# A whole hybrid transformer layer on eight cores: half of one query rounding moves to VectorE, and the last expert stage gets another order of work

## Chip, cores and metric

The kernel runs on 8 NeuronCores of one Trainium2 chip. Every core runs the same program on its own sequence of 256 tokens, with no traffic between cores. The metric is the device time of one execution, in microseconds, of the slowest core.

## What is computed

For each sequence `x` (256 tokens, 128 features), four blocks, each on a normalised input and added to `x`:

```python
x = x + attn_a(layernorm(x))   # 16 heads of 64, one shared key/value head, l2-normed q and k, 2 null keys, causal with a free prefix of 64
x = x + ffn(layernorm(x))      # 8 experts, top 2, hidden 176, squared relu, plus a shared expert
x = x + attn_b(layernorm(x))   # one head of 128, causal
x = x + ffn(layernorm(x))      # the same feed-forward weights again
```

The feed-forward block, for normalised tokens `xf`:

```python
scores = sigmoid(xf @ gate_w.T)
_, sel = top_k(scores + expert_bias, 2)
h   = relu((xf * score) @ w_up[e].T) ** 2      # per chosen expert e, bf16 operands
out = h @ w_down[e].T                           # summed over the two chosen experts
out = out + relu(xf @ shared_w_up.T) ** 2 @ shared_w_down.T
```

## The kernel before

All work of a core is one hand-ordered program per engine, with semaphores between them; there are no loops at run time. The 256 tokens are two tiles of 128 (`TILES`, index `t`), the 16 heads are four quads of four (`QUADS`, index `g`). TensorE (PE) runs idle matmuls (`spin`, L880) where it would otherwise wait.

**Query quads (first attention).** A quad's queries are transposed by PE into a PSUM bank (`transpose_queries`, L909, 1 to 4 on semaphore `s_qT_psum`). They are kept in two parts: ScalarE (ACT) writes the rounded part with two copies of 64 partitions x 512 (`query_rounded`, L767, line L772, `s_q_hi`), and VectorE (DVE) writes the remainder with two subtractions (`query_rests`, L502, L507, `s_q_lo`), each of which waits for the copy of its own half. The scores (`sims`, L925) of a quad wait for `s_q_lo`. In PE's order `sims_of(0)`, `transpose_queries(1)`, `weigh(0)`, `sims_of(1)` follow each other (L1070 to L1073).

**First feed-forward block (`experts(0)`).** The gate logits give `centred` (DVE), a tanh per tile (ACT, L821), and from it the score per tile on GpSimd (POOL, L364), behind `rstd_half`, `rstd_neghalf` (L359) and `rstd2` (L360). DVE meanwhile finds the two best experts (L616 to L624) and joins both in `gate_w` (L628), which PE transposes in `spread` (L1129).

**Second attention.** `normed` of tile 0 is scaled by ACT (L838), that of tile 1 by DVE (L419). PE transposes tile 0 into `yb` and tile 1 into `ring[3]` (L1190), ACT copies the first (L840) and DVE the second (L665) into `tT`; key and query projections wait for both copies.

**Last feed-forward block (`experts_ungated`).** The experts' 176 hidden rows are cut into 11 chunks of 16 rows x 8 experts = 128 partitions, joined in six units (`BLOCK_UNITS`: five of two chunks, one of one). PE turns the centred tokens (L1236) into two banks; DVE rounds one of them to `xb` (L694, bf16), ACT copies the other to `tT` (L862). PE then does the up matmuls of the units (`up`) and of the shared expert (`up_shared`, fp32), and transposes the gates (L1272), which DVE copies to `gates` (L712). The relu and the multiplication by the gates are one DVE instruction per unit (`gated`, L718); for unit 0 (`POOL_UNIT`) ACT does the relu into `plain` (L864) and POOL multiplies (L382). ACT squares units 1 to 4 (L870), DVE units 0 and 5 (`squared`, L725). The shared expert's relus are ACT's (L867), its squares POOL's (L378). PE's `down` adds each squared unit into the two banks `y_banks[3]` (tile 0 is `tr`, tile 1 is `yb`) in the order `DOWN_ORDER = [1, 2, 3, 4, 0, 5]`. At the end DVE joins each tile with `x` (L737) and SyncE (SP) stores both tiles with one DMA (L286).

PE matmul time: a bf16 matmul is one instruction, an fp32 one is shown as two.

Of the kernel before, what the change touches and what calls it, by code (L numbers as in the profile page):

```python
# [6 lines left out]
P = 128  # L7
# [62 lines left out]
SUMMED_BY_ACT = 1  # L70
LONG_FIRST = (1, 0)
# [14 lines left out]
POOL_UNIT, LAST_UNIT = 0, 5  # L86
DOWN_ORDER = [1, 2, 3, 4, 0, 5]


def hybrid_layer(nc, x_in, head_in, kvw_in, wq_in, wout_in, late_in, half_in, sdn_in, out):  # L90
    ctx = ExitStack()
    with ctx:
# [6 lines left out]
        def sem(name):  # L99
# [19 lines left out]
            sem(n) for n in ("q_psum", "qsq", "ss_raw", "ss", "rn", "qn", "qT_psum", "q_hi", "q_lo")]  # L119
        s_sim, s_exp, s_mask = sem("sim"), sem("exp"), sem("mask")  # L120
# [16 lines left out]
                                           for name in ("up_block", "gated", "hq_block")]  # L137
        s_x_shared = [sem(f"x_shared{t}") for t in range(TILES)]
# [93 lines left out]
        plain = sb("plain", [P, 2, SEQ], BF16)  # L232
# [34 lines left out]
        def _(sp):  # L267
# [16 lines left out]
            for t in range(TILES):  # L284
                sp.wait_ge(s_x[t], 4)
            sp.dma_start(out.rearrange("(t p) d -> p t d", p=P), x[:]).then_inc(s_stored, 16)  # L286
            sp.wait_ge(s_stored, 16)

        @block.gpsimd
        def _(pool):  # L290
# [64 lines left out]
            def experts(n):  # L355

                pool.wait_ge(s_rstd, 1 + 2 * n)
                for dst, factor in ((rstd_half, 0.5), (rstd_neghalf, -0.5)):
                    nc.gpsimd.tensor_scalar(dst[:], rstd[:], factor, None, ALU.mult).then_inc(s_factors, 1)  # L359
                nc.gpsimd.tensor_tensor(rstd2[:], rstd[:], rstd[:], ALU.mult).then_inc(s_factors, 1)  # L360
                pool.wait_ge(s_factors, 3 * n + 2)
                for t in range(TILES):
                    pool.wait_ge(s_tanh, TILES * n + t + 1)
                    nc.gpsimd.tensor_scalar(score[:, t], th[:, t], rstd_neghalf[:, t:t + 1], rstd_half[:, t:t + 1],  # L364
                                            ALU.mult, ALU.add).then_inc(s_score, 1)
# [4 lines left out]
            def experts_ungated():  # L370
# [505 lines left out]
        def _(pe):  # L876
# [346 lines left out]
            def experts_ungated():  # L1223
# [8 lines left out]
                for t in range(TILES):  # L1232
                    pe.wait_ge(s_centre[t], 3)
# [49 lines left out]
                for u in DOWN_ORDER:  # L1283
                    down(u)
# [77 lines left out]
```

## Time and profile before

| | us |
|---|---|
| median of 3 runs | 71.26 (70.7 to 71.57) |
| the profiled execution | 70.7 |
| its span on the slowest core (core 5) | 68.2 |
| spans of the 8 cores | 66.9 to 68.2 |
| PE / DVE / ACT / POOL busy | 60.3 / 44.6 / 32.8 / 25.3 |

The span is from the first to the last instruction of the core; 2.5 us of the profiled execution lie around it. Rows of the profile name the engine, the line of the kernel and the tile written and read. PEld is TensorE's weight load, which overlaps PE. A row of the timeline gives start, duration, engine, line, operation, and in brackets the idle time of that engine before it and what ended it; "x4" is four such instructions in a row. Timeline rows overlap a little at their ends, as instructions of an engine are pipelined.

### The profile page before, as it was taken

The numbers are of one execution on the slowest core, as the hardware profiler recorded it, in microseconds if no ns is written. First come the engines' busy times: TensorE is split into PE (matmuls) and PEld (weight loads), VectorE is DVE, ScalarE is ACT, GpSimd is POOL, SyncE is SP. The second block draws the span as 40 slices with busy tenths as digits, with TensorE's granted clock in tenths as the row PEclk, the third lists the DMA queues.
The fourth block names the chain that finished last, engine by engine and source line by source line (L and its number), as shares of the span: only waits on it lengthen the run. The fifth ranks groups of instructions, "written<-read, shape, count | busy, mean of one in ns | idle before, by whom it ended". The sixth has DMA issues, their size and how long they took to land.

```text
span 68.2 us, 1586 instructions; the slowest of 8 cores (66.9 to 68.2 us)
## 1 busy us (share of the span) xinstructions
PE 60.3 (88%) x580; PEld 48.4 (71%) x580; DVE 44.6 (65%) x148; ACT 32.8 (48%) x82; POOL 25.3 (37%) x57
## 2 busy tenths in 40 slices
PE   3989999799789979999999999999978999899720
PEld 2547997688387867898899876887946965777410
DVE  0074168689768599758754696999643529869830
ACT  0442024894963997994000144287232453467700
POOL 5400419595996812991000078300030002429100
PEclk9999999999999999999999999999999999999999
DMA  0947299999222343200000000000000000000002
GB/s 0 146 101 255 64 304 240 161 158 161 39 61 54 100 84 81 61 0 0 0 10 0 0 0 10 0 0 10 0 0 0 0 0 0 0 0 0 0 0 77
DMA packets 3671, 3.71 MB, mean 54 GB/s; under 512 B 464, under 2 KB 3280, under 8 KB 3664
## 3 DMA queue, kind: packets, MB, share of 16 engines
q1 hardware_dynamic: 2944, 2.37, 13.5%
q0 software_dynamic: 144, 0.85, 8.5%
q10 hardware_dynamic: 576, 0.40, 2.8%
q8 instruction: 4, 0.07, 0.5%
q14 instruction: 3, 0.02, 0.1%
HBM read 4.34 MB, written 0.13 MB: 66 GB/s over the span
## 4 chain that ended last, share of the span: by engine, by line
PE 58%; DVE 14%; POOL 7%; ACT 7%; issue 5%; DMA 4%; DVEq 0%
PE ring L878 26%; PE two L878 14%; DMA x_sb<-in_x 4%; PE yb L878 4%; ACT hq L870 4%; PE ring L1129 3%; PE tr L878 3%; POOL rn L319 2%; POOL rstd L305 2%; PE tr L996 2%; DVE ss L485 2%; DVE q L507 2%; PE tr L920 2%; PE ring L1042 1%; DVE hv L718 1%
## 5 line engine op out<-in xcount | busy, mean ns | idle before, releaser
L878 PE MATMUL ring<-idle 128*128 128x256 bf16 x53 | 9.6, 329 | 1.5 <-DVE idle L422 1.1
L305 POOL TENSOR_TENSOR rstd<-mv,neghalf 128x2 f32<-128x2 f32 x3 | 2.2, 734 | 22.2 <-DVE mv L407 22.2
L878 PEld LDWEIGHTS ring<-idle 128*128 128x128 bf16 x53 | 5.8, 116 | 3.5 <-DVE idle L422 1.1
L319 POOL TENSOR_TENSOR rn<-ss,neghalf 128x8 f32<-128x8 f32 x4 | 6.6, 1643 | 3.0 <-DVE ss L494 3.0
L878 PE MATMUL two<-vals,p 128*64 128x65 f32 x192 | 6.5, 224 | 0.7 <-POOL p L330 0.7
L878 PEld LDWEIGHTS two<-vals,p 128*64 128x64 f32 x192 | 6.0, 138 | 1.2 <-issue 1.0
L783 ACT ACTIVATE p<-ring,shift 128x508 f32<-128x508 f32 x8 | 5.1, 684 | 2.5 <-PE ring L878 2.5
L878 PE MATMUL ring<-q,k_hi 128*128 128x508 f32 (+3 forms) x14 | 5.2, 382 | 0.6 <-issue 0.5
L330 POOL TENSOR_SCALAR_AFFINE_SELECT p<-p 128x128 f32<-128x128 f32 (+1 forms) x16 | 4.3, 292 | 3.7 <-ACT p L783 3.5
L878 PE MATMUL ring<-q,k_lo 128*128 128x508 f32 (+3 forms) x14 | 4.8, 364 | 0.0
L878 PE MATMUL ring<-wout,oT 128*128 128x128 f32 x32 | 4.3, 281 | 0.0
L816 ACT ACTIVATE xT<-ring 128x128 f32<-128x128 f32 x2 | 0.6, 278 | 7.7 <-PE ring L1100 7.7
L878 PEld LDWEIGHTS ring<-wout,oT 128*128 128x128 f32 x32 | 3.8, 191 | 0.2
L878 PE MATMUL tr<-idle 128*128 128x256 bf16 x24 | 3.6, 272 | 0.0
L507 DVE TENSOR_TENSOR q<-tr,q 64x512 fp32r<-64x512 f32 x4 | 2.8, 689 | 1.1 <-ACT q L772 1.1
L507 DVE TENSOR_TENSOR q<-yb,q 64x512 fp32r<-64x512 f32 x4 | 2.8, 689 | 1.0 <-ACT q L772 0.9
L878 PEld LDWEIGHTS ring<-q,k_hi 128*128 128x128 f32 (+1 forms) x14 | 2.5, 181 | 1.2 <-issue 0.8
L485 DVE TENSOR_REDUCE ss<-qsq 128x8 f32<-128x512 f32 x3 | 2.0, 679 | 1.9 <-ACT qsq L765 1.9
L527 DVE COPY oT<-tr 128x508 f32<-128x508 f32 x3 | 2.1, 684 | 1.7 <-PE tr L996 1.7
L521 DVE TENSOR_TENSOR on<-two,rd 128x256 f32<-128x256 f32 x8 | 3.0, 420 | 0.1
L827 ACT ACTIVATE hr<-two 128x512 bf16<-128x512 f32 x4 | 2.3, 596 | 1.6 <-PE two L878 1.5
L343 POOL DMA_DIRECT2D half<-in_half x1 | 0.8, 771 | 5.3 <-DMA wq<-in_wq 5.3
(243 smaller groups left out, 155.0 us busy)
## 6 DMA issues: line engine op xcount, KB each, us to landing
half<-in_half POOLq DMA_DIRECT2D x1, 832.0 KB, 10.9
wout<-in_wout SPq DMA_DIRECT2D x1, 512.0 KB, 10.4
wdn_wide<-in_half SPq DMA_DIRECT2D x8, 64.0 KB, 2.3
late<-in_late SPq DMA_DIRECT2D x1, 396.0 KB, 3.0
wq<-in_wq SPq DMA_DIRECT2D x3, 128.0 KB, 4.6
wdn_wide<-in_half SPq DMA_DIRECT2D x8, 24.0 KB, 2.4
kvw<-in_kvw ACTq DMA_DIRECT2D x1, 129.5 KB, 4.8
wq<-in_wq ACTq DMA_DIRECT2D x1, 128.0 KB, 5.1
```

Of the source, the lines that this page charges most:

```text
L305: nc.gpsimd.tensor_tensor(rstd[:], mv[:, :, 1], neghalf[:, 0:TILES], ALU.pow).then_inc(s_rstd, 1)
L319: nc.gpsimd.tensor_tensor(rn[:, g].rearrange("p t h -> p (t h)"), ss[:, g, 1].rearrange("p t h -> p (t h)"), neghalf[:], ALU.pow).then_inc ...
L330: last = nc.gpsimd.affine_select(out=part, in_=part, compare_op=ALU.is_ge, fill=0.0, base=base, pattern=[[0, 2], [step, n]], channel_multi ...
L485: nc.vector.tensor_reduce(ss[:, g, 0].rearrange("p t h -> p (t h)"), qsq[:, g].rearrange("p (h d) -> p h d", d=DH), AX.X, ALU.add).then_in ...
L507: last = tt(q2[other, 2 * g:2 * g + 2, s, :], src[own], q2[own, 2 * g:2 * g + 2, s, :].bitcast(F32), ALU.subtract)
L521: last = tt(on[:, g, t], heads_out[:, t, :, 0:DH], rd[:, g, t].unsqueeze(2).to_broadcast([P, 4, DH]), ALU.mult)
L527: nc.vector.tensor_copy(oT[:, 2 * g:2 * g + 2, 0:MAIN], tr[:, 0:2 * MAIN].rearrange("p (j q) -> p j q", j=2)).then_inc(s_oT, 1)
L783: activate(p0[:, job[1]], src[:, 0:2 * MAIN].rearrange("p (s q) -> p s q", s=2), ACT.Exp, bias=shift[:]).then_inc(s_exp, 1)
L827: activate(hr[:, 2 * u - 2:2 * u, :], UP_BANKS[i].rearrange("p (a b) -> p a b", a=2), ACT.Relu).then_inc(s_relu, 1)
L870: activate(hq[:, BLOCK_UNITS[u][0]:BLOCK_UNITS[u][-1] + 1, :], hv[:, BLOCK_UNITS[u][0]:BLOCK_UNITS[u][-1] + 1, :], ACT.Square).then_inc(s_ ...
L878: return nc.tensor.matmul(out_, lhsT, rhs, start=start, stop=stop, skip_group_check=True)
L1129: last = nc.tensor.transpose((ring[k] if e != 1 else ring[3])[:, at:at + P], gate_w[:, t, e:e + 1].to_broadcast([P, P]), ident)
```

## The change

Four places are edited. (1) For quad 1, DVE writes the rounded part of the first 64 partitions itself and ACT only the second half. (2) In the first feed-forward block POOL computes the score of tile 0 only and does `rstd2` behind it; ACT computes the score of tile 1. (3) In the second attention PE transposes tile 1 first. (4) In the last block `xb` is made tile by tile (tile 1 first), without the three idle matmuls ahead; `up_shared(0)` goes ahead of `up(2)`; POOL gates units 0 and 1; ACT copies the gates and squares units 2, 0, 3, 4; the shared expert's first relu and square are DVE's, the second ones ACT's; POOL computes `x * variance` and PE adds it into the sums with an identity matmul, so that the end is one multiplication by `rstd2` per tile, on ACT for tile 0 and on DVE for tile 1, each tile with a store of its own (from ACT's and SP's queue). `DOWN_ORDER` becomes `[2, 0, 3, 5, 1, 4]`.

```diff
-POOL_UNIT, LAST_UNIT = 0, 5
-DOWN_ORDER = [1, 2, 3, 4, 0, 5]
+POOL_UNITS, LAST_UNIT = (0, 1), 5
+DOWN_ORDER = [2, 0, 3, 5, 1, 4]
+ACT_SQUARES = (2, 0, 3, 4)
...
-            for t in range(TILES):
-                sp.wait_ge(s_x[t], 4)
-            sp.dma_start(out.rearrange("(t p) d -> p t d", p=P), x[:]).then_inc(s_stored, 16)
-            sp.wait_ge(s_stored, 16)
+            sp.wait_ge(s_x[1], 4)
+            sp.dma_start(out[P:SEQ], x[:, 1]).then_inc(s_stored, 16)
+            sp.wait_ge(s_stored, 16 * TILES)
...
+                pool.wait_ge(s_factors, 2)
+                pool.wait_ge(s_tanh, 1)
+                nc.gpsimd.tensor_scalar(score[:, 0], th[:, 0], rstd_neghalf[:, 0:1], rstd_half[:, 0:1],
+                                        ALU.mult, ALU.add).then_inc(s_score, 1)
                 nc.gpsimd.tensor_tensor(rstd2[:], rstd[:], rstd[:], ALU.mult).then_inc(s_factors, 1)
...
-                for k in range(2):
-                    pool.wait_ge(s_relu_shared, 2 + k + 1)
-                    nc.gpsimd.tensor_tensor(sq2[:, k], sr[:, k], sr[:, k], ALU.mult).then_inc(s_sq_shared, 1)
+                for t in range(TILES):
+                    nc.gpsimd.tensor_scalar(x_var[:, t], x[:, t], mv[:, t, 1:2], None, ALU.mult).then_inc(s_x_var, 1)
                 pool.wait_ge(s_gates, 1)
+                for i, u in enumerate(POOL_UNITS):
+                    a, b = BLOCK_UNITS[u][0], BLOCK_UNITS[u][-1] + 1
+                    pool.wait_ge(s_plain, i + 1)
+                    nc.gpsimd.tensor_tensor(hv[:, a:b, :], plain[:, 2 * i:2 * i + 2], gates[:].unsqueeze(1).to_broadcast([P, b - a, SEQ]),
+                                            ALU.mult).then_inc(s_gated[u], 1)
...
             def query_rests(g):
+                if g == ROUNDED_BY_BOTH:
+                    dve.wait_ge(s_qT_psum, g + 1)
+                    nc.vector.tensor_copy(q2[0:DH, 2 * g:2 * g + 2, 0, :], src[0:DH]).then_inc(s_q_hi_dve, 1)
...
-            dve.wait_ge(s_b_tT_psum, 2)
+            dve.wait_ge(s_b_tT_psum, 1)
...
-                dve.wait_ge(s_tT_psum, TILES + 1)
-                nc.vector.tensor_copy(xb[:], ring[1][:, 0:SEQ]).then_inc(s_xb, 1)
+                for i, t in enumerate(LONG_FIRST):
+                    dve.wait_ge(s_xb_psum, i + 1)
+                    nc.vector.tensor_copy(xb[:, t * P:(t + 1) * P], ring[i][:, 0:P]).then_inc(s_xb, 1)
...
-                dve.wait_ge(s_g_psum, EXPERTS + 1)
-                nc.vector.tensor_copy(gates[:], tr[:, 0:SEQ]).then_inc(s_gates, 1)
+                dve.wait_ge(s_up_shared, 2 + 1)
+                ts(sr[:, 0], shared_banks[0], 0.0, None, ALU.max).then_inc(s_relu_shared, 1)
+                dve.wait_ge(s_relu_shared, 2 + 1)
+                tt(sq2[:, 0], sr[:, 0], sr[:, 0], ALU.mult).then_inc(s_sq_shared, 1)
                 dve.wait_ge(s_gates, 1)
...
-                gated(1)
                 gated(2)
                 gated(3)
                 gated(4)
                 gated(LAST_UNIT)
-                squared(POOL_UNIT)
                 squared(LAST_UNIT)
+                squared(1)
                 dve.wait_ge(s_rstd2, 1)
-                for t in range(TILES):
-                    dve.wait_ge(s_y_psum[t], 3)
-                    nc.vector.scalar_tensor_tensor(x[:, t], y_banks[3][t], rstd2[:, t:t + 1], x[:, t],
-                                                   op0=ALU.mult, op1=ALU.add).then_inc(s_x[t], 1)
+                dve.wait_ge(s_y_psum[1], 3)
+                ts(x[:, 1], y_banks[3][1], rstd2[:, 1:2], None, ALU.mult).then_inc(s_x[1], 1)
...
+                act.wait_ge(s_factors, 2)
+                act.wait_ge(s_tanh, TILES)
+                activate(score[:, 1], th[:, 1], ACT.Identity, scale=rstd_neghalf[:, 1:2], bias=rstd_half[:, 1:2]).then_inc(s_score_act, 1)
...
-                act.wait_ge(s_up_block[POOL_UNIT], 1)
-                activate(plain[:], unit_banks[POOL_UNIT].rearrange("p (c q) -> p c q", q=SEQ), ACT.Relu).then_inc(s_plain, 1)
-                for k in range(2):
-                    act.wait_ge(s_up_shared, 2 + k + 1)
-                    activate(sr[:, k], shared_banks[k], ACT.Relu).then_inc(s_relu_shared, 1)
-                for u in range(1, LAST_UNIT):
+                for i, u in enumerate(POOL_UNITS):
+                    act.wait_ge(s_up_block[u], 1)
+                    activate(plain[:, 2 * i:2 * i + 2], unit_banks[u].rearrange("p (c q) -> p c q", q=SEQ), ACT.Relu).then_inc(s_plain, 1)
+                act.wait_ge(s_g_psum, EXPERTS + 1)
+                nc.scalar.copy(gates[:], tr[:, 0:SEQ]).then_inc(s_gates, 1)
+                act.wait_ge(s_up_shared, 2 + 2)
+                act.wait_ge(s_sq_shared, 2 + 1)
+                activate(sr[:, 1], shared_banks[1], ACT.Relu).then_inc(s_relu_shared, 1)
+                act.wait_ge(s_relu_shared, 2 + 2)
+                activate(sq2[:, 1], sr[:, 1], ACT.Square).then_inc(s_sq_shared, 1)
+                for u in ACT_SQUARES:
...
+            act.wait_ge(s_y_psum[0], 3)
+            activate(x[:, 0], y_banks[3][0], ACT.Copy, scale=rstd2[:, 0:1]).then_inc(s_x[0], 1)
+            act.wait_ge(s_x[0], 4)
+            act.dma_start(out[0:P], x[:, 0]).then_inc(s_stored, 16)
...
-                spin(SPINS_HOP, ring[2])
-                for t in range(TILES):
+                for i, t in enumerate(LONG_FIRST):
                     pe.wait_ge(s_centre[t], 3)
-                for dst in (ring[1], ring[2]):
-                    for t in range(TILES):
-                        last = nc.tensor.transpose(dst[:, t * P:(t + 1) * P], normed[:, t], ident)
-                    last.then_inc(s_tT_psum, 1)
+                    nc.tensor.transpose(ring[i][:, 0:P], normed[:, t], ident).then_inc(s_xb_psum, 1)
+                for t in range(TILES):
+                    last = nc.tensor.transpose(ring[2][:, t * P:(t + 1) * P], normed[:, t], ident)
+                last.then_inc(s_tT_psum, 1)
...
                 up(1)
-                up(2)
                 pe.wait_ge(s_tT, TILES + 1)
                 up_shared(0)
+                up(2)
...
                 up(4)
+                pe.wait_ge(s_gates, 1)
+                down_shared(0)
                 pe.wait_ge(s_relu_shared, 2 + 2)
                 up(LAST_UNIT)
-                pe.wait_ge(s_gates, 1)
-                down_shared(0)
                 down_shared(1)
+                for t in range(TILES):
+                    pe.wait_ge(s_x_var, t + 1)
+                    mm(y_banks[3][t], ident, x_var[:, t], False, False)
                 for u in DOWN_ORDER:
                     down(u)
```

## Rows read from the trace of the kernel before

**Rows 1.** Page: the chain that ended last, share of the span by engine.

```profile
PE 58%; DVE 14%; POOL 7%; ACT 7%; issue 5%; DMA 4%; DVEq 0%
```

**Rows 2.** Timeline, 17 to 21 us, quad 1's rounding and what PE does then.

```profile
17.69 0.63 PE L920 MATMUL yb<-shift_ident,qn 128*128 128x128 f32 x4
...
18.66 1.18 ACT L772 CAST q<-yb 64x512 fp32r<-64x512 f32 x2
...
18.95 1.56 PEld L878 LDWEIGHTS two<-vals,p 128*64 128x64 f32 x48 [0.87 <-issue]
...
19.27 1.39 DVE L507 TENSOR_TENSOR q<-yb,q 64x512 fp32r<-64x512 f32 x2 [0.93 <-ACT q L772]
...
20.73 0.19 PEld L878 LDWEIGHTS ring<-q,k_hi 128*128 128x128 f32 x1 [0.22 <-issue]
```

**Rows 3.** Timeline, 40 to 42 us: the gates of the first feed-forward block.

```profile
40.37 0.49 ACT L821 ACTIVATE th<-centred,rstd 128x8 f32<-128x8 f32 x2 [0.77 <-POOL rstd L305]
...
40.81 0.20 POOL L360 TENSOR_TENSOR rstd<-rstd 128x2 f32<-128x2 f32 x1
41.01 0.67 POOL L364 TENSOR_SCALAR score<-th,rstd_neghalf,rstd_half 128x8 f32<-128x8 f32 x2
...
41.48 0.16 DVE L624 MATCH_REPLACE8 marked<-top,biased 128x14 f32<-128x14 f32 x1
...
41.71 0.24 DVE L628 SCALAR_TENSOR_TENSOR gate_w<-marked,score 128x8 f32<-128x8 f32 x2
```

**Rows 4.** Timeline, 50 to 51.4 us: the tiles of the second attention.

```profile
50.09 0.29 DVE L419 TENSOR_SCALAR normed<-normed,rstd 128x128 f32<-128x128 f32 x1 [0.28 <-POOL rstd L305]
...
50.91 0.27 ACT L840 COPY tT<-yb 128x128 f32<-128x128 f32 x1 [0.42 <-PE yb L1190]
51.02 0.29 DVE L665 COPY tT<-ring 128x128 f32<-128x128 f32 x1 [0.64 <-PE ring L1190]
```

**Rows 5.** Timeline, 58 to 61.2 us: last block, tokens turned, first ups, gates.

```profile
58.16 0.60 PE L1236 MATMUL ring<-shift_ident,normed 128*128 128x128 f32 x4
...
58.58 0.42 DVE L694 CAST xb<-ring 128x256 bf16<-128x256 f32 x1 [0.30 <-PE ring L1236]
...
59.23 0.34 PEld L878 LDWEIGHTS two<-xb,wup_mixed 128*128 128x128 bf16 x4 [0.42 <-issue]
...
59.66 0.49 DVE L708 SCALAR_TENSOR_TENSOR gate_rows<-marked,score 128x128 f32<-128x128 f32 x2
...
60.34 0.38 PE L1272 MATMUL tr<-shift_ident,gate_rows 128*128 128x128 f32 x2
...
60.77 0.42 DVE L712 COPY gates<-tr 128x256 f32<-128x256 f32 x1 [0.61 <-PE tr L1272]
```

**Rows 6.** Timeline, 61.2 us to the end: gating, squares, last down matmuls, closing, store.

```profile
61.83 2.21 DVE L718 SCALAR_TENSOR_TENSOR hv<-ring,gates 128x512 bf16<-128x512 f32 x4
61.95 2.42 ACT L870 ACTIVATE hq<-hv 128x512 bf16<-128x512 bf16 x4 [0.37 <-DVE hv L718]
...
64.94 0.22 PE L878 MATMUL yb<-wdn_mixed,hq 128*128 128x128 bf16 x1
...
65.49 0.34 DVE L737 SCALAR_TENSOR_TENSOR x_sb<-yb,rstd,x_sb 128x128 f32<-128x128 f32 x1
65.92 0.41 SPq L286 DMA_DIRECT2D out<-x_sb  x1
```

**Rows 7.** Groups by form: busy us, mean ns | idle before. ACT, then POOL.

```profile
L867 ACT ACTIVATE sr<-ring 128x256 f32<-128x256 f32 x2 | 0.8, 384 | 0.5 <-PE ring L878 0.5
```

```profile
L382 POOL TENSOR_TENSOR hv<-plain,gates 128x512 bf16<-128x512 bf16 x1 | 1.2, 1161 | 0.0
```

**Rows 8.** DMA issues: KB each, median us from issue to landing.

```profile
wdn_wide<-in_half SPq DMA_DIRECT2D x8, 64.0 KB, 2.3
...
wdn_wide<-in_half SPq DMA_DIRECT2D x8, 24.0 KB, 2.4
...
out<-x_sb SPq DMA_DIRECT2D x1, 128.0 KB, 1.9
```

More of the change, by code:

```diff
@@ L231, in hybrid_layer @@
         gates = sb("gates", [P, SEQ])
-        plain = sb("plain", [P, 2, SEQ], BF16)
+        x_var = sb("x_var", [P, TILES, DIM])
+        plain = sb("plain", [P, 2 * len(POOL_UNITS), SEQ], BF16)
         hv = sb("hv", [P, CHUNKS, SEQ], BF16)
@@ L503, in query_rests @@
                 src = (tr, yb)[g % 2][:].rearrange("p (j q) -> p j q", j=2)
+                if g == ROUNDED_BY_BOTH:
+                    dve.wait_ge(s_qT_psum, g + 1)
+                    nc.vector.tensor_copy(q2[0:DH, 2 * g:2 * g + 2, 0, :], src[0:DH]).then_inc(s_q_hi_dve, 1)
                 for s in range(2):
-                    dve.wait_ge(s_q_hi, 2 * g + s + 1)
+                    if g == ROUNDED_BY_BOTH and s == 0:
+                        dve.wait_ge(s_q_hi_dve, 1)
+                    else:
+                        dve.wait_ge(s_q_hi, 2 * g + s + 1 - (g >= ROUNDED_BY_BOTH))
                     own, other = slice(s * DH, s * DH + DH), slice(DH - s * DH, 2 * DH - s * DH)
@@ L624, in experts @@
                     nc.vector.match_replace(marked[:, t, :], top[:, t, :], biased[:, t, :], -LARGEST).then_inc(s_marked, 1)
-                dve.wait_ge(s_score, done + TILES)
+                dve.wait_ge(s_score, 1)
+                dve.wait_ge(s_score_act, 1)
                 for t in range(TILES):
@@ L770, in query_rounded @@
                 for s in range(2):
+                    if g == ROUNDED_BY_BOTH and s == 0:
+                        continue
                     own = slice(s * DH, s * DH + DH)
@@ L1187, in _ @@
             spin(SPINS_LATE)
-            for t in range(TILES):
+            for t in LONG_FIRST:
                 pe.wait_ge(s_normed[t], 2)
@@ L1230, in experts_ungated @@
                     mm(b_logits[t], xT[:, t * P:(t + 1) * P], lt("gate")).then_inc(s_logits, 1)
[L1231 removed]
+                for i, t in enumerate(LONG_FIRST):
+                    pe.wait_ge(s_centre[t], 3)
+                    nc.tensor.transpose(ring[i][:, 0:P], normed[:, t], ident).then_inc(s_xb_psum, 1)
                 for t in range(TILES):
[L1233 to L1237 removed]
+                    last = nc.tensor.transpose(ring[2][:, t * P:(t + 1) * P], normed[:, t], ident)
+                last.then_inc(s_tT_psum, 1)
                 spin(SPINS_NORM, tr)
@@ L1256, in down @@
                         for j in BLOCK_UNITS[u]:
-                            last = mm(y_banks[3][t], hq[:, j, t * P:(t + 1) * P], wdn_mixed[:, j, :], False, u == LAST_UNIT)
-                        if u == LAST_UNIT:
+                            last = mm(y_banks[3][t], hq[:, j, t * P:(t + 1) * P], wdn_mixed[:, j, :], False, u == DOWN_ORDER[-1])
+                        if u == DOWN_ORDER[-1]:
                             last.then_inc(s_y_psum[t], 1)
```

21 lines of the change are left out of this document (8 added, 13 removed).

## Prediction

> **What bounds the kernel now.** I read the shares of the chain that ended last first, then the timeline at each of the four edited places, then the groups and the DMA issues. TensorE holds 58% of the chain, DVE 14%, POOL and ACT 7% each [rows 1]: the end is a relay, so an edit counts only where PE, or at the end the store, waits for the edited engine. I go by the profiled execution: 70.7 us, 68.2 of it span.
>
> **Quad 1's rounding.** PE's transposes end at 18.32; ACT's two copies run 18.66 to 19.84, DVE's two subtractions 19.27 to 20.66, and the first score weights load at 20.73, after 0.22 of idle; PE's own queue was free from 20.51 (18.95 + 1.56) [rows 2]. The change adds one DVE copy of 64 x 512 from PSUM. No such row exists; the subtraction of that shape takes 0.69 and ACT's copy 0.59 (1.18 / 2) [rows 2], and up to 0.9 if the rounded type costs more. I take 0.69, the same engine and shape. DVE starts it at about 18.4, ends at 19.1, and subtracts until 19.1 + 1.3 = 20.4 (two such instructions start 0.6 apart where nothing is waited for, as DVE's gatings do [rows 6]). ACT's half is ready at 19.25 and hides. The remainder comes 0.25 earlier, but PE can use 0.2 of it only: **-0.20** (0 to -0.22; at 0.9 for the copy still near -0.05). Behind it ACT's exponentials start earlier by the same, and they are what the next rounding waits for; the gain travels on.
>
> **Gates of the first block.** POOL's scores run 41.01 to 41.68 and DVE's gate_w starts at 41.71. But the last match_replace ends at 41.64 [rows 3], so once the scores are early the marks are late next, 0.04 before. The scores do become early: POOL's one needs 0.34 and starts 0.20 sooner, as rstd2 moves behind it, so it ends at 41.15; ACT's follows the tanhs that end at 40.86 and needs one more small activate like them (0.25), so 41.15 too. ACT's next work waits for PE until later and covers it. DVE can then start tile 0's gate_w while tile 1's match runs, 0.1 sooner; tile 1's ends at 41.64 + 0.03 + 0.16 = 41.83 instead of 41.95: **-0.11** (0 to -0.2).
>
> **Second attention.** DVE has tile 1 scaled at 50.38, ACT has tile 0 at 50.49, and PE, in order, took the later one first. So ACT copies at 50.91 to 51.18 and DVE at 51.02 to 51.31 [rows 4]. Turned round, PE does tile 1 in the 0.11 that it idled and tile 0 at its old time. DVE ends at about 51.1, ACT at 51.18 as before and last: **-0.13** (-0.05 to -0.15).
>
> **Last block, up to the gates.** PE's four transposes start at 58.16, behind the three idle matmuls; DVE, idle for 0.30, makes xb at 58.58 to 59.00, and up(0) loads at 59.23 [rows 5]. Without the idle matmuls tile 1 can be turned at 57.9 and tile 0 at 58.1. DVE is busy until 58.28 (58.58 - 0.30), then copies two halves of 0.29 each (the tT copy of [rows 4]) about 0.25 apart, the second behind its transpose: 58.8 instead of 59.00. The 0.23 that PE needed after xb I keep: up(0) at 59.03, -0.20. DVE's gate path, queued behind xb, comes 0.13 earlier: gate_rows end at 60.02 instead of 60.15. Before, the gates' transposes waited also for up_shared(0) (start 60.34, ready 60.72) [rows 5]. PE passes 128 fp32 columns in 0.11 (the four transposes: 3 x 0.11 and 0.27 for the last one's own length) [rows 5], so I count 0.44 for an fp32 matmul of 256 columns and, at a quarter of that per matmul, 0.22 for a bf16 pair. PE then holds up(0), up(1), up_shared(0), up(2) from 59.03, 0.22 + 0.22 + 0.44 + 0.22, until 60.13; the transposes are ready at about 60.5, -0.22. ACT copies them: it has plain of unit 0 at 59.44 and of unit 1 until 60.5 (0.6 each, 0.5 apart), then 0.38 for 256 columns [rows 7]: gates at 60.92 instead of 61.19 (60.77 + 0.42) [rows 5].
>
> **Last block, behind the gates.** Before, DVE gated unit 1 right behind the gates and four more in 61.83 to 64.04, 0.6 apart, and ACT's four squares ran without a gap from 61.95 to 64.37; PE's last ten matmuls (units 4, 0, 5) then ended at 65.16, 0.57 between ACT's end and the start of the tenth, 0.057 each [rows 6]. Now DVE first does the shared relu and square, about 0.42 each as for its 256-column gates copy [rows 5], 60.1 to 60.98: hidden, because gates come at 60.92. ACT must wait for that square, then does a relu and a square (0.38 [rows 7] and 0.41) until 61.85, and only then its four squares. So ACT's removed waiting is spent again on the two moved instructions: its squares end at 61.87 + 2.42 = 64.29, 0.08 sooner. POOL: x times variance twice, unseen in the trace, between the small score's 0.34 [rows 3] and the 1.16 of a whole unit [rows 7]; nearer the first, 0.45. It ends at 60.2; up to 0.8 each it stays under the gates. Two gatings of 1.16 [rows 7] run 61.0 to 63.3, DVE squares unit 1 until 63.8, and PE has it done at 64.05, just ahead of ACT's last. The cover is 0.25. PE's added identity matmuls, four instructions of 0.11, fall at 62.4, in waits for hq.
>
> Behind ACT's last square stand 4 matmuls instead of 10: 6 x 0.057 = 0.34. The sums are ready at 64.29 + 0.06 + 0.17 + 0.20 = 64.72 instead of 65.16, **-0.44**. Before, DVE closed both tiles in turn, until 65.83, and SP issued at 65.92 [rows 6], 0.76 after the sums. Now each engine closes one: 0.05 + 0.29 + 0.09 = 0.43, **-0.33**. The part of this block is -0.77, of which the gates' earliness gives only the 0.08. Bounds: -0.3, if another unit becomes last, to -1.0, if ACT starts its squares at once.
>
> **The store.** 128 KB landed in 1.9 us; loads of 64 and of 24 KB took 2.3 and 2.4 [rows 8], so size shows in neither. I take 1.9 for the later of two 64 KB stores (range 1.7 to 2.3). ACT's queue issues about when SP's does. The Trainium skill, page "SBUF — State Buffer", section "The DMA setup-cost knee", has about 2 us fixed plus bytes over 436 GB/s; as an estimate from that page half the bytes would save 0.15, and the sum would be -1.36 instead of the one below. Its section "Can I just issue two DMAs to hit both halves?" says that two stores share the same engines, which takes even this away; the row of 24 KB against 64 KB agrees in that no size effect is seen.
>
> **Sum.** -0.20 - 0.11 - 0.13 - 0.77 = -1.21: 69.5 for the profiled execution, span 67.0. That execution was the fastest of the three shown; on their median of 71.26 it gives 70.05. I predict **70.0**, 1.7% faster. About 2% is what a measurement of this kernel can tell from no change.
>
> **Rivals.**
> (a) Everything lands at the far end: the remainder at -0.22, gates -0.2, block -1.0 and the store 0.2 shorter. For it: DVE has room in all these places. Against: ACT stands between two waits that I find real. -1.75: 69.5, just over 2%. Chance 0.33.
> (b) The gains of the last block are eaten by ACT: it now carries two plain relus, the gates copy, a relu and five squares on the one path. If each handover costs 0.1 more, or the gates' copy slips behind the second plain by 0.3, the block gives -0.4 and the sum is -0.85: 70.4. Chance 0.18.
> (c) POOL becomes the bound, slower than before. It gates two units in series, and one was 1.16 beside DVE's gating, seen only once. If beside the new mix each takes twice, 2.3, unit 1 is gated at 65.6, squared at 66.05, and the last 8 matmuls end near 66.7; the store is issued at 67.1 instead of 65.92, +1.2, and with the other three -0.44 the net is +0.75: 72.0. It decides from 63.55, where the cover of 0.25 is gone. Against it: the row of 1.16 already ran beside DVE's whole gating. Chance 0.06.
> (d) The first three edits give nothing, as something beside PE is late by the same: only -0.77, 70.5. For it: two of the three follow a wait of under 0.15. Against: each has an idle PE in its row. Chance 0.08.
>
> **Numbers.** My forecast, 69.8 to 70.3, has 0.35. Runs of this kernel spread from 70.7 to 71.57, so the range is 69.2 to 71.0; it leaves out (c) and the outer runs of (a). Faster by over 2% (under 69.8): all of (a) and little of mine, 0.36. Slower by over 2%: part of (c) and what I can't see, 0.05. Within: 0.59.
>
> **What would show it.** Right: the score matmuls of quad 1 start with no idle PE ahead of them; gate_w directly behind the match; ACT's and DVE's tT copies ending together; ACT writing the gates 0.27 sooner, measured from the turned tokens; four ACT squares without a gap, unit 4 last; PE's down with four matmuls behind it; both stores issued within 0.1. Wrong: PE waiting for POOL's hv before the end, ACT idle between squares, a store that lands later than 2.3 after its issue, or first squares more than 1.2 after the gates are written.

## The result, and the profile after

The changed kernel takes 69.12 us (median of 4 runs, 68.5 to 69.93), the kernel before 71.05 (4 runs, 70.7 to 71.57). The ratio is 0.972, interval 0.966 to 0.978: 2.8% or about 2.0 us less, with the whole interval beyond 2%. I had forecast 70.0 with a range from 69.2 and put 0.59 on "within 2%". Ratios here and below leave out runs in which one die ran slower than the other, medians of single kernels do not.

The profiled execution took 68.5 us, 66.5 of it span (cores 65.8 to 66.5), against 70.7 and 68.2. PE's share of the chain rose from 58% [rows 1] to 64%:

```profile
PE 64%; DVE 16%; POOL 8%; issue 4%; ACT 3%; DVEq 0%
```

For comparing kernels I use one stretch: from DVE's first copy of kv (line 456 before, 459 after), where all inputs of the first attention are there, to SP's issue of the store. Its start moves with the input loads by more than the whole change (8.5 to 9.8 us from core to core), but from there on the cores differ less (55.98 to 56.11 on six of the eight before, up to 56.79 on the others; 54.56 to 54.83 on seven after, 55.12 on the last), and the median over the eight cores repeats to some 0.02 us (54.68 and 54.69 in two executions of the changed kernel). It fell from 56.11 to 54.68 (medians over the eight cores of each profiled execution): **-1.43**, where my sum was -1.21. By parts:

| part (each from the end of the one above) | before | after | measured | predicted |
|---|---|---|---|---|
| kv copy to quad 1's scores, PE | 10.94 | 10.75 | -0.19 | -0.20 |
| to the scores of the quad behind it | 4.55 | 4.59 | +0.04 | 0 |
| to the transposes of gate_w | 16.70 | 16.62 | -0.08 | -0.11 |
| to kTb of the second attention | 10.16 | 9.95 | -0.21 | -0.13 |
| to x of the second attention, DVE | 4.06 | 4.06 | 0 | 0 |
| to the end of xb | 2.77 | 2.50 | -0.27 | -0.20 |
| to the end of the gates' copy | 2.19 | 2.14 | -0.05 | -0.07 |
| to the end of ACT's last square | 3.18 | 3.08 | -0.10 | +0.19 |
| to the end of the sums | 0.79 | 0.52 | -0.27 | -0.36 |
| to the issue of the store | 0.76 | 0.48 | -0.28 | -0.33 |

(Each is a median rounded by itself.) The first four rows hold the three early edits, -0.45; from x of the second attention on it is the last block, -0.99.

**Quad 1**, timeline of the kernel after, 17 to 21 us, beside [rows 2]:

```profile
17.89 0.68 DVE L509 CAST q<-yb 64x512 fp32r<-64x512 f32 x1
18.35 0.58 ACT L784 CAST q<-yb 64x512 fp32r<-64x512 f32 x1
...
18.49 1.56 PEld L903 LDWEIGHTS two<-vals,p 128*64 128x64 f32 x48 [0.87 <-issue]
...
18.61 1.39 DVE L516 TENSOR_TENSOR q<-yb,q 64x512 fp32r<-64x512 f32 x2
...
20.12 0.19 PEld L903 LDWEIGHTS ring<-q,k_hi 128*128 128x128 f32 x1
```

The new copy is 0.68 long. DVE subtracts right behind it, and the two subtractions end at 20.00. The 48 products of quad 0 leave PE's queue at 20.05 (18.49 + 1.56), and the scores load at 20.12 with no idle ahead: the remainder is no longer what PE waits for.

**Gates of the first block**, timeline after, 40.3 to 41.3 us, beside [rows 3]:

```profile
40.35 0.39 ACT L836 ACTIVATE score<-th,rstd_half,rstd_neghalf 128x8 f32<-128x8 f32 x1
40.37 0.35 POOL L366 TENSOR_SCALAR score<-th,rstd_neghalf,rstd_half 128x8 f32<-128x8 f32 x1
...
40.88 0.16 DVE L633 MATCH_REPLACE8 marked<-top,biased 128x14 f32<-128x14 f32 x1
41.03 0.24 DVE L638 SCALAR_TENSOR_TENSOR gate_w<-marked,score 128x8 f32<-128x8 f32 x2
```

Both scores are there at 40.74, before the last match starts. gate_w starts at the match's end less the 0.01 by which rows overlap, so the marks are now late last. But gate_w of tile 0 did not slip in ahead of tile 1's match, as I had let it: both stand behind it.

**Second attention**, timeline after, 50 to 50.6 us, beside [rows 4]:

```profile
50.13 0.29 DVE L675 COPY tT<-ring 128x128 f32<-128x128 f32 x1 [0.42 <-PE ring L1215]
50.24 0.27 ACT L855 COPY tT<-yb 128x128 f32<-128x128 f32 x1 [0.42 <-PE yb L1215]
50.55 0.73 PEld L903 LDWEIGHTS ring<-tT,late 128*128 128x128 f32 x4 [0.31 <-ACT tT L855]
```

The copies end at 50.42 and 50.51, and PE loads 0.04 behind the later one. In the kernel before this was 0.12, DVE's copy having ended at 51.31 [rows 4]:

```profile
51.43 0.73 PEld L878 LDWEIGHTS ring<-tT,late 128*128 128x128 f32 x4 [0.40 <-ACT tT L840]
```

**Last block up to the gates**, timeline after, 56.9 to 60 us, beside [rows 5]:

```profile
56.99 0.52 PE L1258 MATMUL ring<-shift_ident,normed 128*128 128x128 f32 x2
...
57.36 0.49 DVE L705 CAST xb<-ring 128x128 bf16<-128x128 f32 x2
...
58.08 0.35 PEld L903 LDWEIGHTS two<-xb,wup_mixed 128*128 128x128 bf16 x4 [0.29 <-issue]
...
58.40 1.22 POOL L380 TENSOR_SCALAR x_var<-x_sb,mv 128x128 f32<-128x128 f32 x2
...
59.18 0.42 DVE L723 TENSOR_SCALAR sr<-ring 128x256 f32<-128x256 f32 x1
...
59.61 0.37 ACT L882 COPY gates<-tr 128x256 f32<-128x256 f32 x1
```

**Behind the gates to the end**, the same timeline, beside [rows 6]:

```profile
60.02 2.22 DVE L731 SCALAR_TENSOR_TENSOR hv<-ring,gates 128x512 bf16<-128x512 f32 x4
60.07 2.30 POOL L385 TENSOR_TENSOR hv<-plain,gates 128x512 bf16<-128x512 bf16 x2 [0.44 <-ACT gates L882]
60.15 0.38 ACT L885 ACTIVATE sr<-ring 128x256 f32<-128x256 f32 x1 [0.17 <-DVE sq L725]
...
60.57 0.42 ACT L887 ACTIVATE sq<-sr 128x256 f32<-128x256 f32 x1
...
60.89 2.17 ACT L890 ACTIVATE hq<-hv 128x512 bf16<-128x512 bf16 x4
...
62.27 0.63 DVE L738 TENSOR_TENSOR hq<-hv 128x256 bf16<-128x256 bf16 x2
...
63.30 0.28 PE L903 MATMUL yb<-wdn_mixed,hq 128*128 128x128 bf16 x2
63.56 0.37 ACT L896 ACTIVATE x_sb<-tr,rstd 128x128 f32<-128x128 f32 x1 [0.49 <-PE tr L903]
63.68 0.35 DVE L748 TENSOR_SCALAR x_sb<-yb,rstd 128x128 f32<-128x128 f32 x1 [0.79 <-PE yb L903]
63.96 0.39 ACTq L898 DMA_DIRECT2D out<-x_sb  x1
64.06 0.37 SPq L290 DMA_DIRECT2D out<-x_sb  x1
```

ACT's four squares take 2.17 now and took 2.42 before [rows 6]; that is the largest difference from my working. DVE's row ends at 62.90, ACT's at 63.06, and PE's last eight matmuls run without a gap behind both: the block ends in a near tie. The store's two halves, DMA issues of the page after, beside [rows 8]:

```profile
out<-x_sb ACTq DMA_DIRECT2D x1, 64.0 KB, 1.6
out<-x_sb SPq DMA_DIRECT2D x1, 64.0 KB, 2.1
```

**Outside the span.** The measured time also holds what lies around the slowest core's span. In the profiled execution after that was 2.0 us, in the one before 2.5. The experiments come back to it, and none of them explains it.

### The profile page after: what moved, and what is told of

Read it like the earlier page. It is cut to its first block, busy times and chain, and to the rows that moved or that the text cites. A ratio compares the mean times of both kernels' runs of the same rounds, so it can differ in the third digit from the quotient of the medians.

```text
span 66.5 us, 1594 instructions; the slowest of 8 cores (65.8 to 66.5 us)
## 1 busy us (share of the span) xinstructions
PE 60.1 (90%) x581; PEld 48.4 (73%) x581; DVE 45.0 (68%) x149; ACT 33.7 (51%) x85; POOL 26.2 (39%) x57
## 4 chain that ended last, share of the span: by engine, by line
PE 64%; DVE 16%; POOL 8%; issue 4%; ACT 3%; DVEq 0%
PE ring L903 29%; PE two L903 13%; PE yb L903 5%; POOL rn L323 5%; PE tr L903 5%; PE ring L1154 3%; PE tr L1021 2%; DVE ss L488 2%; DVE qn L503 2%; DVE q L516 2%; POOL p L334 2%; PE ring L1067 1%; DVE on L530 1%; POOL rstd L309 1%; PE tr L945 1%
## 5 line engine op out<-in xcount | busy, mean ns | idle before, releaser
L903 PE MATMUL ring<-idle 128*128 128x256 bf16 x50 | 9.0, 332 | 1.1 <-DVE idle L425 1.1
```

The source lines that it names most:

```text
L903: return nc.tensor.matmul(out_, lhsT, rhs, start=start, stop=stop, skip_group_check=True)
```

## The experiments

"Stretch" is the one defined above; "outside" is a run's time less its longest span, as the median over the runs that the ratio uses.

**The changed kernel again, and its two halves.** The edits are those of the diff. The first run is the changed kernel itself.

> The changed kernel once more, unchanged, with five rounds. In the two traces the stretch from the first keys (kv) to the issue of the last store fell by 1.42 us on the median core (56.1 to 54.68) and the landing of the store is the same to 0.05; the median of the runs fell by 1.93. Theory A (what the segments show is all, the rest is chance in the input loads and in what lies around the span): ratio 0.980, between 0.975 and 0.985, so -1.3 to -1.6 us. Theory B (the change also shortens something outside that stretch by 0.5 us): ratio 0.972 again.

Measured: 0.9755 (0.9713 to 0.9798), stretch 54.69, outside 2.02 (2.46 beside it for the kernel before). The middle core's span fell from 67.45 to 65.92, the slowest core's from 68.05 to 66.55. So something outside the stretch did get shorter, by about 0.4.

The kernel before with the diff's hunks for quad 1, the first block's scores and the tiles of the second attention:

```
+ nc.vector.tensor_copy(q2[0:DH, 2 * g:2 * g + 2, 0, :], src[0:DH]).then_inc(s_q_hi_dve, 1)
...
+ activate(score[:, 1], th[:, 1], ACT.Identity, scale=rstd_neghalf[:, 1:2], bias=rstd_half[:, 1:2])
...
- for t in range(TILES):
+ for t in LONG_FIRST:
      pe.wait_ge(s_normed[t], 2)
```

> The kernel before with the first three edits alone (rounding, score, order of the transposes). Segments of the two traces give -0.17, -0.08 and -0.20, so -0.45 us in the stretch from kv to the store's issue, ratio 0.994. If the edits covered each other (one late wait in place of another), less than -0.3. My prediction's own terms were -0.20, -0.11, -0.13, -0.44 in sum.

Measured: 0.9952 (0.992 to 0.9983), stretch 55.66 (-0.45), outside 2.65.

The changed kernel with just these hunks undone:

> The changed kernel with the first three edits undone: the last block's edits alone. The segments give -0.99 us from the closing of the second attention to the store's issue (9.69 to 8.70), ratio 0.986. The prediction had -0.77. If the missing 0.5 us of theory B hangs on the store or the closing, this kernel shows it alone: ratio 0.979 or below.

Measured: 0.979 (0.9739 to 0.9842), stretch 55.13 (-0.98), outside 1.71. The two halves add up in the stretch: -0.45 - 0.98 = -1.43. On the time of the whole run they add up as well as these intervals can tell: 0.9952 x 0.979 = 0.974, where both together gave 0.9755.

**Which wait order costs PE.** In the changed kernel PE's waits for the two tT copies, with the last arriving one second:

```
- pe.wait_ge(s_b_tT_act, 1)
  pe.wait_ge(s_b_tT_dve, 1)
+ pe.wait_ge(s_b_tT_act, 1)
```

> The changed kernel with PE's two waits for the tT copies in the other order: DVE's first, ACT's second. In the kernel before DVE's copy was the last and was waited for second, and PE followed 0.12 us behind it; in the changed kernel ACT's is last and is waited for first, and PE follows 0.04 behind. Theory W (the wait passed last costs the 0.08): from the normed tile to kTb the 3.43 becomes 3.51 or, if a wait that is already passed costs, less. Theory D (a copy of DVE from PSUM hands over later than one of ACT): 3.43 stays.

Measured: from the normed tile to kTb 3.49 instead of 3.43, stretch 54.74, ratio 0.9784 (0.9734 to 0.9835). The timeline of this kernel, 50 to 51 us:

```profile
50.34 0.29 DVE L675 COPY tT<-ring 128x128 f32<-128x128 f32 x1 [0.42 <-PE ring L1215]
50.46 0.27 ACT L855 COPY tT<-yb 128x128 f32<-128x128 f32 x1 [0.42 <-PE yb L1215]
50.83 0.73 PEld L903 LDWEIGHTS ring<-tT,late 128*128 128x128 f32 x4 [0.37 <-DVE tT L675]
```

The load comes 0.10 behind ACT's end, 0.04 with the other order. So 0.06 of this edit's -0.21 comes from PE waiting first for the copy that arrives last, which I had not counted; it explains most of the 0.08 I was short.

The same on a larger scale: ahead of up(0) PE has four waits in a row (wup_mixed, down cast, xb, centred), and loads 0.23 behind xb. The first two are moved to where they are long satisfied, and the last two change places; the x matmuls go ahead of down_shared(1).

```
+ pe.wait_ge(s_up_mixed, 2)     # ahead of the transposes of x
+ pe.wait_ge(s_down_cast, 1)
...
  pe.wait_ge(s_centred, TILES * 2)
+ pe.wait_ge(s_xb, TILES)
```

> The changed kernel with two moves on PE: the two long-satisfied waits (up_mixed, down_cast) are taken ahead of the block and the wait for centred ahead of that for xb, and the identity matmuls that add x stand before down_shared(1) instead of behind it. Theory 1 (the 0.26 us between the end of xb and up(0) is PE's handling of four waits in a row): xb to up(0) falls to about 0.1, and everything up to the gates comes 0.1 to 0.15 sooner only if DVE's gate path isn't what holds the gates. Theory 2 (it is the idle matmuls ahead or a fixed handover from DVE): 0.26 stays. For x: PE idles 0.3 us before down_shared(1), so its queue of downs starts 0.3 sooner; but I hold unit 1 (GpSimd, then DVE's square) for what ends last, so the sums end at most 0.1 sooner. If PE's own queue is the bound, 0.3 sooner.

Timeline of this kernel, 56.2 to 57.3 us:

```profile
56.24 0.49 DVE L705 CAST xb<-ring 128x128 bf16<-128x128 f32 x2
...
56.85 0.35 PEld L903 LDWEIGHTS two<-xb,wup_mixed 128*128 128x128 bf16 x4 [0.18 <-issue]
```

0.12 behind xb instead of 0.23 (58.08 behind 57.85). But the gates' copy ended only 0.06 sooner, as DVE's way to gate_rows was not touched. ACT's squares began and ended 0.13 sooner, because the shared square of DVE was no longer late for ACT; DVE's row, which starts with the gates, only 0.06. The sums followed DVE's row: the stretch was 54.62, -0.06. So here, where the near tie is broken, it is DVE that ends last. The ratio, 0.9766 (0.9707 to 0.9825), can't tell this from the changed kernel.

**What makes xb earlier.** First the front of the last block alone on the kernel before (xb by tile, tile 1 first, the idle matmuls gone), then each half of it. Without the idle matmuls:

```
- spin(SPINS_HOP, ring[2])
```

by tile, idle matmuls kept:

```
- for t in range(TILES):
+ for i, t in enumerate(LONG_FIRST):
      pe.wait_ge(s_centre[t], 3)
+     nc.tensor.transpose(ring[i][:, 0:P], normed[:, t], ident).then_inc(s_xb_psum, 1)
```

> The kernel before with xb made by tile and no idle matmuls ahead of the turned tokens, nothing else. In the changed kernel xb ended 0.27 sooner; here too, and all behind it: -0.27 up to the gates and to the store's issue, ratio 0.996. If the gates' transposes, which stand here behind up_shared(0) as before, hold it back, less. Time outside the span: 2.5 if it is nothing of this part.

> The kernel before without the three idle matmuls ahead of the turned tokens; xb stays whole. The transposes can start 0.08 us sooner at most (58.16 to 58.08, when the second tile is centred), so xb ends 0.05 to 0.1 sooner and the ratio is 0.999. If the time outside the span hangs on these matmuls, it falls from 2.5 to 2.0 and the ratio is 0.992.

> The kernel before with xb made by tile, the idle matmuls kept. The first half can't start before 58.45, as its transpose starts at 58.16, the second follows 0.25 later: xb ends at 58.95 to 59.0, 0 to 0.05 sooner. The two parts of the front would then each be worth under 0.1 alone and 0.27 together. If the time outside the span hangs on this part, 2.0 instead of 2.5.

| kernel | x to the end of xb | stretch | ratio | outside |
|---|---|---|---|---|
| before | 2.77 | 56.11 | | 2.5 |
| no idle matmuls | 2.73 | 56.06 | 0.9899 (0.9831 to 0.9967) | 1.71 |
| xb by tile | 2.73 | 56.05 | 0.9931 (0.9895 to 0.9968) | 1.95 |
| both | 2.49 | 55.83 | 0.9873 (0.9833 to 0.9913) | 1.99 |

(Beside the two halves the kernel before had 2.33 outside, beside both together 2.66.)

Each alone gives 0.04 to 0.06, both together 0.28. Timelines show why. Without the idle matmuls, 58.4 to 60 us:

```profile
58.41 0.51 DVE L414 TENSOR_SCALAR normed<-x_sb,mv 128x128 f32<-128x128 f32 x2
...
58.98 0.66 PE L1235 MATMUL ring<-shift_ident,normed 128*128 128x128 f32 x4
...
59.45 0.42 DVE L694 CAST xb<-ring 128x256 bf16<-128x256 f32 x1 [0.27 <-PE ring L1235]
```

By tile with the idle matmuls kept:

```profile
58.42 0.51 DVE L415 TENSOR_SCALAR normed<-x_sb,mv 128x128 f32<-128x128 f32 x2
...
59.09 0.38 PE L1236 MATMUL ring<-shift_ident,normed 128*128 128x128 f32 x2
...
59.40 0.49 DVE L696 CAST xb<-ring 128x128 bf16<-128x128 f32 x2 [0.20 <-PE ring L1236]
```

Counted from the start of DVE's two `normed`, PE turns at 0.37 in the changed kernel (56.62 to 56.99), at 0.57 without the idle matmuls (both tiles are waited for), and at 0.67 by tile behind the idle matmuls. One edit removes the wait for the second tile, the other the work in front of it, and each leaves the other in place.

**What paces the squares.** POOL gates only unit 0, as before, and DVE gates unit 1:

```
- POOL_UNITS, LAST_UNIT = (0, 1), 5
+ POOL_UNITS, LAST_UNIT = (0,), 5
...
+ gated(1)
  gated(2)
```

> The changed kernel with GpSimd gating unit 0 alone and DVE unit 1, first in its row. DVE's gating then takes 0.6 more and ACT's squares wait for it one by one: squares 0.60 apart and not 0.51 as in the changed kernel, their end 0.6 to 0.7 later, the sums 0.6 later. This was my unseen term: I took 0.60 for ACT's own pace. If 0.60 were ACT's own pace where its input is in PSUM's neighbourhood or bank, the changed kernel would not have shown 2.17 for four; so I expect the wait. If GpSimd's second unit is what ends the changed kernel, this one gains back 0.1 of it.

Timeline of this kernel, 59.9 to 63.5 us:

```profile
59.93 0.69 DVE L731 SCALAR_TENSOR_TENSOR hv<-two,gates 128x512 bf16<-128x512 f32 x1
...
60.54 2.21 DVE L731 SCALAR_TENSOR_TENSOR hv<-ring,gates 128x512 bf16<-128x512 f32 x4
...
61.26 2.19 ACT L891 ACTIVATE hq<-hv 128x512 bf16<-128x512 bf16 x4 [0.36 <-DVE hv L731]
```

Stretch 55.27, +0.59 on the changed kernel, as one whole-unit gating of DVE is 0.6. It all shows at the first square (+0.45, ACT now idle for 0.36) and behind the squares (+0.13). I had expected the squares to be 0.60 apart again; they took 2.19. The first starts 0.04 behind DVE's gating (61.26 behind 61.22), so ACT takes it as soon as it is there; but unit 0, which POOL gated by 61.15, stands second, and the next square starts at 62.31, 0.49 behind the end of its gating. The one run took 70.08 with 3.18 outside.

Does GpSimd's second unit end the changed kernel? In e4's kernel ACT squares unit 1 last, and DVE squares unit 0, gated by POOL at about 61.1, instead:

```
- DOWN_ORDER = [2, 0, 3, 5, 1, 4]
- ACT_SQUARES = (2, 0, 3, 4)
+ DOWN_ORDER = [2, 3, 5, 0, 4, 1]
+ ACT_SQUARES = (2, 3, 4, 1)
...
- squared(1)
+ squared(0)
```

> The kernel of the moved waits and the earlier identity matmuls, and now DVE squares unit 0, the first that GpSimd gates, and ACT squares unit 1 as its last; the order of the downs follows. If GpSimd's second unit with a DVE square behind it is what ends last, the end from the gates to the sums shortens by 0.1 us (3.59 to about 3.5), since ACT takes unit 1 without a wait. With the moved waits it is 0.15 to 0.2 below the changed kernel. If PE holds the end, nothing changes.

Timeline of this kernel, 59.9 to 63 us:

```profile
59.94 2.22 DVE L731 SCALAR_TENSOR_TENSOR hv<-ring,gates 128x512 bf16<-128x512 f32 x4
...
60.75 2.26 ACT L890 ACTIVATE hq<-hv 128x512 bf16<-128x512 bf16 x4
...
62.19 0.63 DVE L738 TENSOR_TENSOR hq<-hv 128x256 bf16<-128x256 bf16 x2
...
62.87 0.11 PEld L903 LDWEIGHTS tr<-wdn_mixed,hq 128*128 128x128 bf16 x2 [0.22 <-DVE hq L738]
```

Stretch 54.88, 0.26 worse than e4. DVE's squares start behind its own gating (ends 62.16) whichever units they are, and PE waits for DVE, now with twelve matmuls behind instead of eight. So POOL's unit 1 was not late; DVE's own row was. The ratio (0.9693, 0.9644 to 0.9741, from three runs) can't decide this: what lies outside the stretch varies more than 0.2. Here ACT's squares take 2.26: with units 2, 3 and 4 in a row the third starts at 61.86, 0.04 behind the end of its gating at 61.82, while the second, which ACT reached late, still starts 0.52 behind the first.

**PE's added matmuls.** The changed kernel without the two waits for x times the variance and their four matmuls:

> The changed kernel without the four identity matmuls that add x times the variance (x is then missing from the output). If PE's own queue holds the end, the sums are ready 0.44 us sooner (squares' end to sums 0.52 to about 0.1, which its own length forbids, so 0.37 at least). If unit 1 (GpSimd gates it, then DVE squares it) holds the end, less than 0.05 changes. I expect the second.

Stretch 54.69, sums 0.51 behind the squares: unchanged. The four matmuls lie in PE's waits for the squares. (68.19 for the one run.)

**The ending.** On the kernel before only the ending of the diff: x enters the sums, ACT closes tile 0, two stores.

> The kernel before with the ending alone: x times variance on GpSimd, identity matmuls into the sums, one closing on ACT and one on DVE, two stores. From the rows of the changed kernel the closing and the handover cost 0.48 instead of 0.76, so -0.28 in the stretch from the closing of the second attention to the store's issue, if the 0.44 of added matmuls fall into waits; +0.16 if they don't. GpSimd's two new instructions take 1.22 (0.61 each, I had 0.45) and must end before the shared relu at 61.0, else its squares come later. If the time outside the span, 2.5 before and 2.0 or less in four kernels with the last block's edits, hangs on the ending, it falls to 2.0 here; if on the rest of that block, it stays 2.5.

Stretch 55.81 (-0.30), closing 0.46 instead of 0.67, handover to SP 0.03 instead of 0.09; ratio 0.9861 (0.9829 to 0.9893), outside 1.73. Next, the changed kernel with DVE closing both tiles:

> The changed kernel with both closings on DVE, tile 0 first, and both stores kept. DVE's closing of the changed kernel took 0.35 (I had 0.29), ACT's 0.37. Two in turn on DVE end 0.2 later than the one (0.27 apart, the first ready 0.06 sooner): sums to closed 0.45 becomes 0.65. If the second engine is worth nothing, because tile 1's sum is ready last anyway, 0.45 stays.

Timeline of this kernel, 63.4 to 64 us:

```profile
63.40 0.35 DVE L749 TENSOR_SCALAR x_sb<-tr,rstd 128x128 f32<-128x128 f32 x1 [0.68 <-PE tr L901]
63.66 0.34 DVE L749 TENSOR_SCALAR x_sb<-yb,rstd 128x128 f32<-128x128 f32 x1
```

Closing 0.61, stretch 54.82: ACT's part saves 0.14, as DVE closes tile 0 while PE still sums tile 1. The rest of the ending's gain is the handover, 0.06, and the cheaper last step. (68.53, one run.)

**The store and the time outside.** One store in the changed kernel, and two in the kernel before:

```
- sp.dma_start(out[P:SEQ], x[:, 1]).then_inc(s_stored, 16)
...
- act.dma_start(out[0:P], x[:, 0]).then_inc(s_stored, 16)
+ sp.dma_start(out.rearrange("(t p) d -> p t d", p=P), x[:]).then_inc(s_stored, 16)
```

> The changed kernel with one store of 128 KB from SP again, behind both tiles, and none from ACT. Time outside the slowest core's span was 2.46 us in the kernel before and 2.65 with the early edits alone, but 2.02, 1.71 and 2.14 in the three kernels with the last block's edits. Theory S (the two stores shorten what lies behind the span by 0.4 to 0.5 us): this kernel is slower than the changed one by about 0.5, ratio 0.982. Theory N (the store is nothing, as I predicted; the time outside is chance or hangs on the rest): the same as the changed kernel, 0.975, with 2.0 outside.

> The kernel before with nothing but the store split: tile 0 from ACT's queue, tile 1 from SP's. Theory S: ratio 0.993 to 0.995, the time outside the span falls from 2.46 to about 2.0, the span itself stays. Theory N: 1.000, and the ACT queue's store costs or gains nothing.

One store in the changed kernel: stretch 54.75 (+0.06, the handover 0.09 again), landing 1.9; ratio 0.9703 (0.9641 to 0.9766), but this rests on two runs, and the median of all six is 69.57, so as a time it stays inconclusive. Two in the kernel before: stretch 56.03 (-0.08), both halves landing 1.6 after issue, 0.9948 (0.9913 to 0.9982), outside 2.54, unchanged. The split is worth the handover and at most 0.3 of landing; it is not what lowers the time outside.

Since that time seemed to change with any edit, three kernels with one wait that is always satisfied (`act.wait_ge(s_consts, 1)` or `pool.wait_ge(s_consts, 1)`) ask whether an added instruction alone moves it.

> The kernel before with one more wait on ACT at the head of the last block, for a semaphore that was reached 50 us earlier. Theory L (the time outside the span is a level of each build, whatever the edit does): it may come out at 1.7, 2.0 or 3.1 instead of 2.5, with the segments unchanged to 0.02. Theory E (an edit of the last block makes it): it stays at 2.5 and the ratio is 1.000.

> The same with the added wait on GpSimd. Theory L: any of the levels, theory E: 2.5. If both this and the one on ACT stay at 2.5, theory L is weak.

> The changed kernel with the same added wait on GpSimd. Theory L: the 2.0 may become 2.5 or 3.1, and then the ratio rises from 0.975 to 0.982 or 0.99 with the same segments. Theory E: 2.0 and 0.975.

Before, ACT: 1.0015 (0.9975 to 1.0055), outside 2.58. Before, POOL: 1.001 (0.9979 to 1.0042), 2.49. After, POOL: 0.9748 (0.9688 to 0.9807), 1.95. No stretch changed beyond 0.02. An added wait on ACT or POOL moves nothing. None was added on PE, and every kernel whose time outside fell also has a changed PE program in the last block: that PE's program makes the difference stays untested.

## Why the prediction was right or wrong

Each of the four edits shortened the stretch, as forecast, each early one to within 0.08. But the gain was too small in my sum. Of the 0.9 between 70.0 and 69.12, 0.2 is the base (71.26, where the kernel before measured 71.05), 0.2 the stretch (-1.43 for -1.21), and 0.5 the time outside the span. The last block alone came to -0.98, at the far end of my bounds for it, though ACT did not start its squares at once, which was my condition for that end.

**The step of the mechanism that failed** is "ACT's removed waiting is spent again on the two moved instructions: its squares end at 61.87 + 2.42 = 64.29, 0.08 sooner". I read 2.42 for four squares without a gap [rows 6] as ACT's pace. It was DVE's: the gatings end at 61.92, 62.51, 63.11 and 63.71, and the squares start at 61.95, 62.55, 63.15 and 63.74, each 0.03 to 0.04 behind its own. The row marks no idle, because at full pace two of these squares overlap by about 0.1 (the first of the kernel after ends at 61.51, the second starts at 61.41) and the wait took only some 0.08 of that. In the kernel after the same four took 2.17, 0.52 apart. Two things make that so: unit 0 from POOL stands second, which alone is enough (2.19 in the run with one unit on POOL), and ACT, held by the moved relu and square, starts 0.18 behind the first gating's end (60.89 behind 60.71); no run has this late start with three DVE units in a row. The two moved instructions cost what I gave them (the first square 0.91 behind the gates, I had 0.95). From the gates' end to the last square's I had 0.95 + 2.42 = 3.37 and it was 3.08: 0.29 of the gain. With this term right, or with the one outside the span below, the forecast would have been 69.7 or 69.5, and 69.12 inside a range of the same width. The Trainium skill, page "ScalarE: Activation LUTs", section "What ACT_TABLE_LOAD costs", gives such an instruction 186 ns plus 0.833 per element and lets two in a row overlap by about 93, by my estimate from it 0.61 and 0.52 apart; the trace after agrees (0.61 each, 0.52 apart). The two plain relus of the same size took 1.09 together there, so 0.5 apart, and that 0.5 I had used in the prediction myself without asking why the squares should be slower.

**Terms of the sum that were off in size.** Tokens turned: -0.27 where I had -0.20; the run of each half shows that the gain exists only when both hold. Second attention: -0.21 where I had -0.13, of which the order of PE's two waits is 0.06. Behind the last square: 0.52 where I had 0.43, as DVE's last square (62.90) leaves unit 1's matmuls directly ahead of unit 4's: this is the cover of 0.25 for which I had named POOL, and DVE, not POOL, uses it up. Closing and handover: 0.48 where I had 0.43, DVE's closing being 0.35 and not 0.29, with a handover of 0.03 and not 0.09. Quad 1 -0.19 for -0.20, of which 0.04 is given back by the next quad's scores, the scores of the experts -0.08 for -0.11: ACT's took 0.39 where I had 0.25, but hid, and the 0.03 is the slip-in of tile 0 that did not occur. For the two-pointer score the same section of the Trainium skill's page "ScalarE: Activation LUTs" adds 93 ns for each pointer operand, 0.38 by my estimate, and the trace agrees. POOL's x_var took 0.61 each, not 0.45, and hid, as bounded. With the 0.29 these make up the difference between -1.21 and -1.43 to within rounding.

**The term that was put at nothing** is the time outside the span: I took 2.5 us over unchanged (69.5 for the execution, 67.0 for its span) and gave no reason, and it fell to about 2.0. In size this was the larger miss, 0.4 to 0.5 of the gain, and **its cause stays open**. The runs speak against an added wait on ACT or POOL (2.58, 2.49), the split store (2.54) and the early edits (2.65) as its cause. It fell with the ending alone (1.73), the front alone (1.99), either half of the front (1.71, 1.95), and was 3.18 in the one run with POOL on a single unit. In some kernels it hardly varies (1.67 to 1.77 over ten runs of two), in the kernel before it ranged from 1.85 to 2.9; no run links it to a piece of work. The trace of the kernel before covers the span and did not show it. And I had set the sum on a median of 71.26, from three runs; over 11 to 19 runs beside the experiments the kernel before took 70.3 to 70.6.

**The rivals.** (a) was nearest in size, for another reason: its terms were the early ones at their far end and an earlier start of ACT's squares, and ACT's waits were all real. (b) gave ACT's handovers 0.1 more each; none of them took more, and the gates' copy did not slip. (c) did not occur: a gating by POOL was 1.17 beside DVE's, and unit 1 was ready at 62.37, with DVE free for it at 62.5. (d) is excluded by the run of the early edits alone, -0.45. On the store, half the bytes landed in 1.6 to 2.2 (3.3 once, in the kernel with earlier waits), and 128 KB in 1.9: two stores of one kernel differ by more than the 0.15 that the knee of the Trainium skill's page "SBUF — State Buffer", section "The DMA setup-cost knee", would give, so no run here shows it.

No version tried is measurably better than the changed kernel: the best stretch, 54.62 with earlier waits, is 0.06 shorter.

## What to carry to other kernels

A row of instructions without a marked gap is not evidence of the engine's own pace. Compare the start of each with the end of what it reads; if every one starts 0.03 behind its supplier, the pace belongs to the supplier, and another source for one of them can shorten the whole row.

Two edits that remove two waits ahead of the same instruction are priced together: alone each was worth 0.05, both 0.28. And where an engine waits for several semaphores, the one that arrives last goes first, and those long satisfied go elsewhere.

Read the gain of a small change from a stretch whose median over the cores repeats, here to 0.02 us, and keep it apart from what lies around the span, which moved by 0.9 between kernels (1.71 to 2.65) without any of the edits explaining it.

## What the runs showed of the hardware

Waits that TensorE has still to pass behind the last arrival cost time even when they are long satisfied: its first load came 0.23 behind xb with four waits in a row ahead of up(0), 0.12 with two of them moved away and the order of the other two turned; of two waits, 0.04 where the later arrival is waited for first, 0.10 to 0.12 where it is second. SP issues a store 0.03 behind the last write when it waits for one semaphore and 0.09 when for two. A GpSimd multiply of 128 x 128 by one value per partition took 0.61 to 0.66, not quite twice the 0.35 of a multiply and add on 128 x 8.
